# Running the first chunk's projection and norm of a gated feed-forward inside attention's last repeat

**Trace summary.** The page is one execution under the profiler, slowest core; times in us unless marked ns, Lnnn a source line. Parts: engine busy times, 40 slices in busy tenths (PEclk is TensorE's granted clock), DMA queues, the critical chain, the costliest instruction groups (busy, mean ns, idle before and its releaser), DMA issues. The chain is left out here.

```text
span 2068.1 us, 31795 instructions
## 1 busy us (share of the span) xinstructions
PE 1896.9 (92%) x10738; PEld 1122.1 (54%) x10738; DVE 1368.5 (66%) x1709; ACT 938.5 (45%) x1145; POOL 1271.1 (61%) x827
## 2 busy tenths in 40 slices
PE   6999999999999999999996999999669798888787
PEld 3555555555555555555554788887434353444346
DVE  5666665656566666666562444444379999999997
ACT  2454545454545545454543332332364746455334
POOL 1777676777777776767765222222146877859654
PEclk9999999999999999999997999999779999999899
DMA  2210111111010101011111112210224444344431
GB/s 95 98 47 31 46 36 41 40 41 45 31 46 30 46 30 46 30 46 36 42 61 60 49 52 74 78 51 10 90 103 142 154 149 137 133 143 161 150 107 61
DMA packets 49143, 148.20 MB, mean 72 GB/s; under 512 B 6274, under 2 KB 7042, under 8 KB 47684
## 3 DMA queue, kind: packets, MB, share of 16 engines
q1 hardware_dynamic: 49092, 147.55, 20.7%
HBM read 124.20 MB, written 23.33 MB: 71 GB/s over the span
## 5 line engine op out<-in xcount | busy, mean ns | idle before, releaser
L315 POOL TENSOR_TENSOR a_acc<-a_acc,a_e 128x1024 f32<-128x1024 f32 (+3 forms) x256 | 502.8, 1964 | 88.4 <-ACT a_e L373 76.4
L373 ACT ACTIVATE a_e<-a_ps 128x1024 f32<-128x1024 f32 (+3 forms) x384 | 346.2, 918 | 339.1 <-PE a_ps L489 184.9
L1569 POOL TENSOR_TENSOR m_hc<-m_hs,m_cs 128x1024 f32<-128x1024 f32 x128 | 302.3, 2371 | 156.3 <-DVE m_hs L1958 109.6
L504 PE MATMUL a_po<-a_e,a_v 128*64 128x512 f32 (+3 forms) x1536 | 334.6, 549 | 0.7 <-ACT a_e L373 0.5
L1958 DVE TENSOR_TENSOR_SCAN m_hs<-m_pa,m_pb 128x1024 f32<-128x1024 f32 x128 | 292.3, 2284 | 9.4 <-issue 3.6
L315 POOL TENSOR_TENSOR a_acc<-a_e 128x1024 f32<-128x1024 f32 x64 | 153.4, 2397 | 225.9 <-ACT a_e L373 225.9
L575 DVE TENSOR_REDUCE a_part<-a_ps 128x2 f32<-128x1024 f32 (+3 forms) x256 | 252.0, 1016 | 55.0 <-PE a_ps L458 54.9
L1818 PE MATMUL m_py<-m_hc,m_idf 128*128 128x512 f32 x512 | 247.6, 607 | 0.0
L1601 ACT ACTIVATE m_pa<-m_dt,m_av 128x1024 f32<-128x1024 f32 x128 | 144.4, 1145 | 142.7 <-DVE m_hs L1958 142.1
L504 PEld LDWEIGHTS a_po<-a_e,a_v 128*64 128x64 f32 x1536 | 95.9, 136 | 166.9 <-issue 109.9
L483 PE MATMUL a_ps<-a_qh,a_kh 64*128 64x512 f32 (+3 forms) x768 | 168.4, 435 | 5.3 <-DVE a_xl L551 5.2
(11 more groups left out here) (212 smaller groups left out, 3322.9 us busy)
## 6 DMA issues: line engine op xcount, KB each, us to landing
m_cs<-readout_rows SPq DMA_DIRECT2D x128, 512.0 KB, 3.7
a_xb<-in_xT SPq DMA_DIRECT2D x32, 512.0 KB, 4.2
attended<-a_ots SPq DMA_DIRECT2D x64, 256.0 KB, 2.0
f_ot<-attended SPq DMA_DIRECT2D x8, 2048.0 KB, 8.0
a_w<-in_wpk SPq DMA_DIRECT2D x32, 257.0 KB, 2.7
a_e<-in_xT SPq DMA_DIRECT2D x4, 512.0 KB, 8.8
f_xt<-in_x_tok SPq DMA_DIRECT2D x8, 256.0 KB, 7.9
f_raw<-in_w_hid SPq DMA_DIRECT2D x2, 1024.0 KB, 9.1
```

What stands on the lines that cost most here:

```text
L315: pool.tensor_tensor(acc[:, c, :, lo:BANK], before[:, :, lo:BANK], e[:, slot, :, lo:BANK], ALU.add).then_inc(add_done, 1)
L373: act.activation(e[:, slot, :, lo:BANK], ps[:, at, :, lo:BANK], ACT.Exp).then_inc(s_free, 1)
L504: m = pe.matmul(po[h * DK:(h + 1) * DK, lo:BANK], v[:, slot, j, h * DK:(h + 1) * DK], e[:, exp_no(0, c, j) % ESLOTS, h, lo:BANK], start=(j ...
L1569: pool.tensor_tensor(hc[:, s % HC, :], hs[:, s % HS, :], cs[:, s % CS, :], ALU.mult).then_inc(hc_done, 1)
```

**Starting point.**

| | before |
|---|---|
| median of 3 runs | 2070.02 us |
| profiled execution, its own time | 2069.92 us |
| its span in the profile | 2068.1 us |
| PE (TensorE matmul) busy | 1896.9 us, 92% |
| POOL (GpSimd) busy | 1271.1 us, 61% |
| DVE (VectorE) busy | 1368.5 us, 66% |
| ACT (ScalarE) busy | 938.5 us, 45% |

**Reference program.**

```python
x = layernorm(x + attention(x, Wq, bq, Wk, bk, Wv, bv, Wo))     # x: (4, 1024, 128), 16 heads of 64
x = layernorm(x + gated_ffn(x, w1, w2, h1, h2, w3))             # silu(w1 x) * (w2 x), gelu(h1 .), gelu(h2 .), w3 .; hidden 512
x = layernorm(x + mamba(x, ...))
x = layernorm(x + ternary_ffn(x, ...))
# attention ends with  concat(heads) @ Wo ;  keys allowed: own half for the first half of the queries, causal for the second
```

**Modification.** The gated feed-forward becomes a class whose engine programs are called in parts from attention's programs, with no seam between two programs. In LAST, three steps are new: "project" (the multiplication with Wo of chunk 0, all weight splits on ScalarE and three on VectorE, the sum and its moments), "normed" (the power on GpSimd, the norm and two weight splits on VectorE) and "turned" (the transposes, the high and low parts, the copy on GpSimd); their results use attention's bank `pj`. The gated buffers are laid over attention's. In START, units alternate between two PSUM banks, the low parts of batches 1 to 3 move to GpSimd, the low part of batch 0 comes first on VectorE, and the waits for constants come later.

```diff
-def attention(nc, xT, wpk, ident, masks, pick, ot_d, following):
+def attention_and_gated(nc, xT, wpk, ident, masks, pick, ot_d, following, x_tok, scales, s3, y_d):
...
-    FIRST = [s for s in MID if s[1:2] != (-1,)]
-    LAST = [s for s in MID if not ahead(*s)]
+    FIRST = [s for s in MID if s[1:2] != (-1,)] + [("staged",)]
+    LAST = read("""
+        score 0 0, max 1 6, max 1 7, score 0 1, pv -1 6, fold, pv -1 7, drain -1, score 0 2, pv 0 0, turn 1
+        score 0 3, score 1 0, sum -1, pv 0 1, pv 0 2, pv 0 3, invert -1, drain 0, project, score 1 1, scale -1
+        score 1 2, normed, score 1 3, pv 1 0, pv 1 1, pv 1 2, turned, score 1 4, score 1 5, pv 1 3, sum 0, invert 0
+        pv 1 4, pv 1 5, scale 0, score 1 6, score 1 7
+    """)
     START = read("""
-        unit 0, unit 1, max 0 0, unit 2, max 0 1, unit 3, max 0 2, max 0 3, values 0, turn 0, max 1 0, values 1
-        max 1 1, max 1 2, max 1 3, max 1 4, max 1 5
-    """) + [("stage", b) for b in range(1, BATCH)]
+        unit 0, unit 1, max 0 0, unit 2, max 0 1, unit 3, stage 1, stage 2, stage 3, max 0 2, max 0 3, constants
+        values 0, turn 0, max 1 0, values 1, max 1 1, max 1 2, max 1 3, max 1 4, max 1 5
+    """)
...
+        def unit_bank(g, n):
+            return po if isinstance(g, int) and g == 0 and n % 2 else pj
...
+            def tokens_lo(b):
+                cols = slice(b * CTX, (b + 1) * CTX)
+                pool.wait_ge(x_hi, b + 1)
+                pool.tensor_tensor(xl[:, cols], e[:, b].rearrange("p h q -> p (h q)"), xh[:, cols].bitcast(F32),
+                                   ALU.subtract).then_inc(staged, 1)
...
+            def slot_unstaged(n):
+                if isinstance(n, int) and n == 0:
+                    act.wait_ge(x_lo, 1)
+                elif isinstance(n, int) and n < BATCH:
+                    act.wait_ge(staged, n)
...
             def sums(g, c):
                 pe.wait_ge(pj_free, sum_turn(g, c))
+                if isinstance(g, int) and g == ITERS - 1 and c == 0:
+                    pe.wait_ge(gated.tr_lo, 1)
...
-                    if kind == "stage":
-                        pe.wait_ge(x_lo, at[0] + 1)
+                    if kind == "staged":
+                        pe.wait_ge(staged, BATCH - 1)
+                    elif kind == "project":
+                        pe.wait_ge(pj_free, turn(is_job, g, "sum", -1) + 1)
+                        gated.tensor(pe, kind)
+                    elif kind == "turned":
+                        gated.tensor(pe, kind)
+                    elif kind == "constants":
+                        pe.wait_ge(const_dve, CONSTS)
+                        pe.wait_ge(const_pool, 1)
...
             pairs(pe, steps)
+            gated.tensor(pe, "main")
...
+        hh = lay("f_hh", [P, 2, KC, HID], F32R, over["a_xh"])
+        ah = lay("f_ah", [P, 3, KC, BANK], F32R, over["a_qh"])
...
+        pu = bank[:, 0:4, :]
+        py, pz, pt = (bank[:, b, :].rearrange("p (t d) -> p t d", t=TILES) for b in (4, 5, 6))
+        first = bank[:, 7, :].rearrange("p (t d) -> p t d", t=TILES)
...
-            power(4)
-            keep(LN)
+            if part == "normed":
+                pool.wait_ge(half_ok, 1)
+                power(4)
+                return
+            if part == "turned":
+                keep(LN)
+                return
...
-            weights_lo(0)
-            weights_lo(1)
-            norm1(0)
-            weights_lo(2)
-            tokens_lo(0)
-            weights_lo(3)
+            if part == "project":
+                for k in range(3):
+                    weights_lo(k)
+                norm1(0)
+                return
+            if part == "normed":
+                normed(r1, x1n, 0)
+                weights_lo(3)
+                weights_lo(4)
+                return
+            if part == "turned":
+                tokens_lo(0)
+                return
```

More of the change, by code:

```diff
@@ L34, with __init__, sb, weights @@
 WCOLS = 4 * P + 2
-def attention(nc, xT, wpk, ident, masks, pick, ot_d, following):
+class GatedInputs:
+    def __init__(self, nc, ctx, ot_d, x_tok, wo, w_in, w_hid, w_out):
+        def sb(name, columns):
+            return ctx.enter_context(nc.sbuf_tensor(name, [P, *columns], F32))
+        self.ot = sb("f_ot", [PAIRS, BANK])
+        self.xt = sb("f_xt", [TILES, P])
+        self.wo = sb("f_wo", [PAIRS, P])
+        self.sources = [w_in[0], w_in[1], w_hid[0], w_hid[1], w_out]
+        self.raw = [sb(f"f_raw{k}", [source.shape[1]]) for k, source in enumerate(self.sources)]
+        self.sources += [wo, x_tok[0], ot_d[0]]
+        self.ot_in, self.xt_in, self.wo_in, *self.raw_in = (
+            ctx.enter_context(nc.semaphore(f"f_{name}_in")) for name in ("ot", "xt", "wo", "raw0", "raw1", "raw2", "raw3", "raw4"))
+    def weights(self, sp):
+        *sources, wo, x_tok, _ = self.sources
+        sp.dma_start(self.wo[:, :, :], wo).then_inc(self.wo_in, 16)
+        sp.dma_start(self.xt[:, :, :], x_tok).then_inc(self.xt_in, 16)
+        for raw, source, raw_in in zip(self.raw, sources, self.raw_in):
+            sp.dma_start(raw[:, :], source).then_inc(raw_in, 16)
+    def outputs(self, sp):
+        sp.dma_start(self.ot[:, :, :], self.sources[-1]).then_inc(self.ot_in, 16)
+def attention_and_gated(nc, xT, wpk, ident, masks, pick, ot_d, following, x_tok, scales, s3, y_d):
     ITERS = BATCH * PAIRS
@@ L155, in attention @@
     with ExitStack() as ctx:
+        over = {}
         def sb(name, shape, dt):
+            over[name] = -(-nc.sbuf_base // 32) * 32
             return ctx.enter_context(nc.sbuf_tensor(name, shape, dt))
@@ L190, in attention @@
         mkb = sb("a_mkb", [P, 6, P], BF16)
-        ps = ctx.enter_context(nc.psum_tensor("a_ps", [P, RING, 2, BANK], F32))
-        po = ctx.enter_context(nc.psum_tensor("a_po", [P, BANK], F32))
-        pj = ctx.enter_context(nc.psum_tensor("a_pj", [P, BANK], F32))
+        bank = ctx.enter_context(nc.psum_tensor("a_bank", [P, 8, BANK], F32))
+        ps = bank[:, 0:2 * RING, :].rearrange("p (s h) q -> p s h q", h=2)
+        po, pj = bank[:, 2 * RING, :], bank[:, 2 * RING + 1, :]
         held = sem("a_held")
@@ L204, in attention @@
         x_lo = sem("a_x_lo")
+        staged = sem("a_staged")
         w_in = [sem(f"a_w_in{i}") for i in range(2)]
@@ L226, in attention @@
         CONSTS = 5
+        def unit_bank(g, n):
+            return po if isinstance(g, int) and g == 0 and n % 2 else pj
+        gated = Gated(nc, ctx, following, ot_d, x_tok, scales, s3, ident, y_d, over, bank)
         block = ctx.enter_context(nc.Block())
@@ L268, in _ @@
             following.weights(sp)
+            gated.load_constants(sp)
             load(1, 1)
@@ L285, in _ @@
                 sp.wait_ge(xb_in[c], 16 * (ITERS // 2))
+            gated.sync(sp)
         @block.gpsimd
@@ L328, in steps @@
                         add(g, *at)
+                    elif kind == "stage":
+                        tokens_lo(at[0])
+                    elif kind in ("normed", "turned"):
+                        gated.gpsimd(pool, kind)
                     elif kind == "scale":
@@ L336, in _ @@
             split_weights(1, 1)
+            gated.gpsimd(pool, "constants")
             pairs(pool, steps)
+            gated.gpsimd(pool, "main")
         @block.scalar
@@ L354, in project_hi @@
                 act.wait_ge(pj_done, turn(is_job, g - 1, "unit", n) + 1)
-                act.activation((qh if query else kh)[:, slot, cols], pj[:, :], ACT.Identity,
+                act.activation((qh if query else kh)[:, slot, cols], unit_bank(g, n)[:, :], ACT.Identity,
                                bias=w[:, slot, at:at + 1]).then_inc(pj_hi, 1)
@@ L361, in exponentials @@
                 slot = exp_no(0, c, j) % ESLOTS
+                slot_unstaged(n)
                 if positive(n - ESLOTS + 1):
@@ L394, in steps @@
                         tokens_hi(at[0])
+                    elif kind in ("project", "turned"):
+                        gated.scalar(act, kind)
                     elif kind == "unit":
@@ L404, in _ @@
             pairs(act, steps)
+            gated.scalar(act, "main")
         @block.tensor
@@ L415, in project @@
                     pe.wait_ge(w_split, g + 1)
-                if positive(turn(is_job, g - 1, "unit", n)):
+                if isinstance(g, int) and g == 0:
+                    if n >= 2:
+                        pe.wait_ge(pj_free, n - 1)
+                else:
                     pe.wait_ge(pj_free, turn(is_job, g - 1, "unit", n))
+                dst = unit_bank(g, n)
                 at = (g // PAIRS) * CTX + half * BANK
                 hi, lo = (x[:, bass.ds(at, BANK)] for x in (xh, xl))
-                pe.matmul(pj[:, :], wh[:, slot, cols], hi, start=True, stop=False)
-                pe.matmul(pj[:, :], wh[:, slot, cols], lo, start=False, stop=False)
-                pe.matmul(pj[:, :], wl[:, slot, cols], hi, start=False, stop=True).then_inc(pj_done, 1)
```

(122 more changed lines are left out.)

9 lines of the change are left out of this document (removed).

**Forecast.** TensorE was taken to bound attention's repeats, so savings at both ends add: 9 us in the opening and 14.5 at the seam, about 23 us, giving 2047 us, between 2040 and 2055.

**Effect.** Run time went down by 1.2%.

The changed kernel takes 2043.99 us, the median of four runs (2042.45 to 2046.85), against 2069.8 us before (also four runs, 2066.88 to 2070.13); the ratio is 0.9882 with a 95% interval of 0.987 to 0.9894. The forecast was 2047 us. The profiled execution took 2043.29 us, with a span of 2041.5 us.

The account below looks back on a forecast made before the run.

Parts of the forecast that it names:

- The repeats are bound by TensorE: Attention's repeats: TensorE busy 61.94 of 62 us after the opening, so savings or additions on its path move everything behind.
- The opening: 9 us: Ahead of attention's repeats: the first score starts about 9 us earlier, from 2 + 2 + 5.2.
- the first term: Opening: with batch 0's low part first, the weights set the first matmul's start, about 2 us earlier.
- The other two terms: Opening: a second bank saves about 2 us; low parts made on GpSimd end the first score's wait of 5.22 us.
- The projection costs about 9 us in the last repeat: Last repeat, TensorE busy: the projection's 64 matmuls, at 1.16 us for eight, cost about 9 us.
- The first gated layer 14 to 15 us earlier by the seam alone: Seam: first gated layer right behind the last sums, at 1123 to 1124 instead of 1138.05 us.
- only 10 to 11 us later: End of attention: last sums at about 1122 us of the old time scale instead of 1111.38.
- TensorE's idle time ahead of the transposes: Seam: TensorE still idles some 3 us twice.
- No gain from TensorE's clock: Seam: since TensorE still idles some 3 us twice, no gain from its clock is expected.

**Why the prediction was right, and which terms were off.**

The change saved 25.8 us (2069.8 to 2043.99), where 23 were forecast: 2047 us with a range of 2040 to 2055. The main cause is two gains of about the same size at the two ends of attention: in the profiled executions the first score starts 10.0 us earlier, and the stretch from attention's last values matmuls to the first gated layer (the seam) is 10.9 us shorter. What is between them stayed bound by TensorE (1038.3 of 1038.6 us busy), so the first gain moved everything behind it. With the opening alone put back, the kernel took 2058.0 us, 14.0 more, and its first gated layer lay 12.8 us later; with the projection, norm and transposes put back behind attention's end, still in one program, it took 2054.6, 10.6 more, and the first gated layer lay 8.4 us later.

- **The repeats are bound by TensorE, so a saving ahead of them moves everything behind it.** Right. With the opening put back, the first score and the last values matmuls lay within 0.03 us of where they had been before the change (37.79 against 37.82, 1077.77 against 1077.76); the changed kernel had them at 27.82 and 1066.44.
- **The opening: 9 us, as 2 for the early low part, 2 for the second bank and 5.2 for the low parts moved to GpSimd.** The first score came 10.0 us earlier, so the sum was near, but the first term was mis-sized: the first matmul gained 0.4 us (10.00 to 9.59), not 2. The weights became the last to arrive, as forecast, but GpSimd needed longer for them beside VectorE's work: an operation of 0.19 us lasted 1.22 and ended 0.05 us after VectorE's subtraction did, and one of 0.41 lasted 0.84. In all kernels with the early low part the first of them took 1.16 us or more, and with the opening put back 0.19. The other two terms held: the second unit followed the first after 1.41 us instead of 3.21, and with those low parts alone put back on VectorE the wait of 5.22 us returned and the first score started 5.4 us later. The 2.4 us that are left were not told apart; in an execution with the same opening but slower matmuls (eight of the values in 2.04 us instead of 1.13) the first score came at 28.94, so about 1.1 of them goes with faster matmuls.
- **The projection costs about 9 us in the last repeat.** It cost 7.41: eight matmuls of the values in 1.16 us were too dear a measure for a run of 64.
- **The first gated layer 14 to 15 us earlier by the seam alone.** This step failed: it was 10.9 (the stretch fell from 60.29 to 49.41 us). One program instead of two gave 3.9 of them, the move into the last repeat 7.0. The forecast named the right engine, as the last sums wait for GpSimd in every one of these kernels, but it put them only 10 to 11 us later, at about 1122 on the time scale of the kernel before. They came 14.8 later, at 1126.2 on that scale (1114.84 in the changed kernel, which has the values matmuls 11.32 us earlier). GpSimd's row of work in the kernel before had no gap in which a later start or more work could have hidden:

```profile
1095.01 2.38 POOL L315 TENSOR_TENSOR a_acc<-a_e 128x1024 f32<-128x1024 f32 x1 [2.55 <-ACT a_e L373]
1097.34 1.28 POOL L323 TENSOR_TENSOR a_ots<-a_ou,a_rs 128x512 f32<-128x512 f32 x1
1098.57 9.35 POOL L315 TENSOR_TENSOR a_acc<-a_acc,a_e 128x1024 f32<-128x1024 f32 x4
1107.88 1.26 POOL L323 TENSOR_TENSOR a_ots<-a_ou,a_rs 128x512 f32<-128x512 f32 x1
1109.10 2.13 POOL L315 TENSOR_TENSOR a_acc<-a_acc,a_e 128x512 f32<-128x512 f32 x2
```

By the forecast's own terms, a start 9 us later plus a copy of 2.48 and a power of 1.03, the last sums would have been 12.5 us later; it left 2 us out without a reason. In the changed kernel the row started 7.7 us later (1091.42, which is 1102.74 on that scale) and took 23.3 us instead of 16.2. The 7.1 more are the power (1.03), the copy (3.08, though it takes 0.61 where nothing of VectorE's runs beside it) and 3.3 us of gaps, less 0.4 by which the other work was shorter. The gaps, which the forecast had at nothing, are 1.05 waiting for the norm, 1.43 for an exponential that TensorE's late scores held up, and 0.86 for the reciprocals.

- **TensorE's idle time ahead of the transposes (6.85 us against the 3 expected) was not the price of the seam.** Its causes are shown: the power stood 5.8 us in GpSimd's queue, and the norm took 3.13 us instead of 1.11. With the power moved ahead, 4.19 us of the idle time stayed, and the stretch fell by 2.5 us; with GpSimd held besides until the norm was done, no idle time was left, and yet the stretch was only 0.9 us below the changed kernel's. What counts there is GpSimd's own row of work: counted from the last values matmuls it ended after 48.3 us in the changed kernel, after 45.8 with the power ahead and after 46.5 with GpSimd held.
- **No gain from TensorE's clock.** Wrong for the execution that was profiled. In the first gated layers matmuls that took 0.63 us before took 0.39 to 0.40, and the stretch to the projection of chunk 1 fell by 1.75 us at a granted clock of 0.92 (before 0.83). Of the 1.3 us saved in the repeats, about 1 goes with the opening: the three kernels that wait 5.22 us ahead of the first score have 13 matmuls in the 4 us from it and took 1039.5 to 1040.0 us for the repeats, the four that don't wait have 20 to 27 and took 1037.8 to 1038.9. What was saved behind the seam is not shown to be the change's: from the first gated layer to the mixer it was 329.0 us before and 326.0 in the changed kernel, but 326.2 to 328.5 in five other kernels whose code there is the changed kernel's.

In the profiled executions the forecast had the seam 3.6 us too good, the opening 1 us too poor, and at nothing the 5.7 us that the repeats, the gated chunks and the mixer gave. These errors went in opposite directions, and that the total came out only 3 us below the forecast is in part luck.

**What to carry to other kernels.**

When work is moved under another stage, its price is read on the engine that ends that stage: its whole queue in order, with the gaps that the moved work puts into the other engines' supply, and not the sum of its durations. A short operation in the middle of a dependent chain (here a power of 1 us) waits in order behind long ones that don't depend on it. When VectorE and GpSimd are made to work at the same time, take the durations from a place where both run, not from one where either runs alone: here a copy took 3.08 us or 0.61.

**What the runs showed of the hardware.**

VectorE and GpSimd held each other up for whole instructions here. A piece of the norm (128x128) of 0.33 us, from SBUF to SBUF with one input of that size, took 2.36 us beside a GpSimd addition of 2.34; with GpSimd held, all four pieces took 0.34. In the other direction GpSimd's copy of 0.61 us took 3.08 beside VectorE's subtractions of two SBUF inputs, and in the opening 0.19 us became 1.22. Not all work does so: VectorE's maxima, which read PSUM, took 2.35 us for two beside GpSimd's subtractions in the changed kernel's opening, as in the kernel before, where GpSimd was idle.

The Trainium skill, page "SBUF — State Buffer", section "Who interferes with whom", says that the two engines share a pair of ports under an exclusive lock: a VectorE instruction in a two-port mode, or one with two inputs in SBUF beside a GpSimd instruction that reads SBUF, contends with GpSimd, and the second to issue waits until the first is done. These traces agree, in both directions: 2.36 us against an addition of 2.34, and an operation that ended 0.05 us after the subtraction beside it. In which mode the norm's pieces ran is not in the trace.

Behind a short idle time TensorE's granted clock was at its lower level (1.2 of 2.4 GHz) in some executions and not in others. Behind the same matmuls and a wait of 2.46 to 2.47 us four sums took 1.08 us in two kernels, where the granted clock of the seam's stretch was 0.93 and 0.96, and 1.98 in two others, where it was 0.87 in both. What decides it is not shown. Nor is it shown that this makes the spread of the changed kernel's four runs (2042.45 to 2046.85), as their mean granted clocks are alike, 0.974 to 0.975.
